# Decoder block on one core: one unrolled list of timed steps, experts on pairs of units, and normalising and masking off VectorE

### What is the reference?

```python
x = layernorm(x + attn(x))      # 16 heads of 8, softmax over 512 keys, own residual, layer norm with gamma and beta
x = layernorm(x + xattn(x, ctx))  # 16 heads, 77 keys, only the 32 largest scores of each row are kept, softmax over them
x = layernorm(x + ffn(x))       # 8 experts of 512 hidden, the best two of each token
# ffn, per expert e, with comb[t, e] the gate's weight of token t (0 for all but two experts):
h = silu(xt @ w1[e]) * (xt @ w3[e])
out = out + comb[:, e:e + 1] * (h @ w2[e])
```

### What was edited?

The hardware loop and the tables of positions go. All steps of all units are written into one list with a time each, the list is sorted by these times, and every engine walks the sorted list once. The times only set the order of the work on each engine; the waits are still semaphores. The experts of units 2 to 7 run on pairs of units, so their matmuls have 512 columns; those of units 0 and 1 stay at 256. Normalising moves from VectorE to ScalarE, with a scale and a shift that GpSimd computes. The mask of the selection, one VectorE instruction before, becomes a Relu on ScalarE and a multiplication on GpSimd. The split of the row maxima (now two bf16 parts instead of three), the gate's arithmetic and the whole scaling of the experts' input go to GpSimd. Exponentials, the exponentials of the selection and the Silu of the experts are each steps of their own in the list.

```diff
-def prologue(): ...
-def body(b, back=0): ...
-def epilogue(): ...
+GROUPS = ((0,), (1,), (2, 3), (4, 5), (6, 7))
+LEAD = 100
+SLOT = 92
+START = (0, 22) + tuple(LEAD + SLOT * n for n in range(NU - 2))
+END = LEAD + SLOT * (NU - 2)
+EXPS = (22, 52) + tuple(t + 24 for t in START[2:])
+FFN = ((171, 275), (278, 416), (422, 600), (606, END + 86), (END + 90, END + 172))
+def tensor_free(t):
+    return within(t, 0.5, 0.5, 0.2, 0.55, 0.9)
+def plan():
+    def self_attention(u):
+        for i in range(MT):
+            t = START[u] + MAX_GAP[u] * i
+            put(t, "max", u, i)
+            put(t + 0.9, "vmax", u, i)
...
+        for i in range(MT):
+            t = EXPS[u] + EXP_GAP[u] * i
+            put(t, "exp", u, i)
+            put(t + 0.6, "pexp", u, i)
+            if i % 4 == 3:
+                put(t + 3.8, "value", u, i // 4)
...
+    def experts(g):
+        t0, t1 = FFN[g]
+        places = spread(t0, t1, [1] * (TILES[g] + 3), tensor_free)
...
+        for n in range(TILES[g]):
+            for dt, name in ((0, "w1"), (0.7, "silu"), (0.9, "w3"), (1.6, "h3"), (2, "hid")):
+                put(places[n] + dt, name, g, n)
+            put(0.8 * places[n + 2] + 0.2 * places[n + 3], "down", g, n)
...
+    return [step[2:] for step in sorted(steps)]
...
-            with eng.Fori(2, B) as b:
-                walk(body(b), body(b, 1))
...
+            for name, x, i in steps:
...
+                    for k in range(FC // per):
+                        last = mm(dst[:, k * size:(k + 1) * size], w[:, e, (c0 + k) * P:(c0 + k + 1) * P], src, start=True, stop=True)
...
-                    last = v.tensor_scalar(dst[:, t, :], hres[:, t, :], mv[:, t, 0:1], rstd[:, t:t + 1], ALU.subtract, ALU.mult)
+                    last = copy(dst[:, t, :], hres[:, ln, t, :], scale=rstd[:, ln, t:t + 1], bias=shift[:, ln, t:t + 1])
...
-                            v.scalar_tensor_tensor(Ec[:, rows, :].rearrange("p a b -> p (a b)"),
-                                                   Sc[:, x.par, rows, :].rearrange("p a b -> p (a b)"), TAKEN,
-                                                   Ec[:, rows, :].rearrange("p a b -> p (a b)"), ALU.is_equal,
-                                                   ALU.mult).then_inc(s["masked"], 1)
+                elif name == "taken":
+                    act.wait_ge(s["select_step"], 56 * nth(x, i, G))
...
+                    nc.scalar.activation(part, part, ACT.Relu, scale=2.0 / TAKEN, bias=minus_one[:, :]).then_inc(s["marked"], 1)
+                elif name == "mask":
...
+                    tt(Ec[:, rows, :], Ec[:, rows, :], Sc[:, x % 2, rows, :], ALU.mult).then_inc(s["masked"], 1)
...
+                elif name == "silu":
+                    n = TILE0[x] + i
+                    act.wait_ge(s["h1_ready"], n + 1)
+                    ge(act, "hidden_done", n - 1)
+                    nc.scalar.activation(sg[:, n % 2, :], bank_of("w1", x, i)[:, :], ACT.Silu).then_inc(s["h1_done"], 1)
```

More of the change, by code:

```diff
@@ L61 @@
 NET = 8
-NF = E * FC // 2
 NST = PARTS * PARTS
+LN1, LN2, LN3, LN4 = range(4)
+GROUPS = ((0,), (1,), (2, 3), (4, 5), (6, 7))
+GROUP_OF = [next(g for g, us in enumerate(GROUPS) if u in us) for u in range(NU)]
+TILES = [16 * len(us) for us in GROUPS]
+TILE0 = [sum(TILES[:g]) for g in range(len(GROUPS) + 1)]
 def head(g, j):
     return 8 * (g // 2) + 2 * j + g % 2
[L71 to L90, removed]
@@ L93, in at @@
[L93 to L115, removed]
-    steps = []
[L117 to L120, removed]
@@ L123, in named @@
[L123 to L147, removed]
@@ L160 @@
[L160 to L203, removed]
@@ L206, in schedule_rest @@
[L206 to L215, removed]
@@ L241 @@
[L241 to L264, removed]
-        spread(numbered(left, "select_value", 0, G), later(END_VALUE[0])),
-        spread(named(left, *JOINS), END_JOIN[0]),
-        spread(named(last, "first_value") + numbered(last, "first_max", 0, G), END_FIRST),
-        spread(numbered(last, "select", 0, 4 * G), END_SELECT[1]),
-        spread(numbered(last, "select_turn", 0, G), END_VALUE[1]),
-        spread(numbered(last, "select_value", 0, G), later(END_VALUE[1])),
-        spread(named(last, *JOINS), END_JOIN[1]))
-    return [step for place in sorted(beside) for step in beside[place]]
@@ L304, in banks_filled, with slot, nth, per_expert @@
-def banks_filled(name):
-    return RING_READ[name][0] if name in RING_READ else 0
-def ring_places(steps, start):
-    places = []
-    for name, x, i in steps:
-        places.append(start)
-        start += banks_filled(name)
-    return places, start
+def slot(u):
+    return u % 4
+def nth(u, i=0, per=1, inc=1):
+    return (u * per + i + 1) * inc
+def per_expert(g):
+    return TILES[g] // E
+LEAD = 100
+SLOT = 92
+START = (0, 22) + tuple(LEAD + SLOT * n for n in range(NU - 2))
+END = LEAD + SLOT * (NU - 2)
@@ new lines @@
+MAX_GAP = (0.7, 0.7) + (0.95,) * 6
+EXPS = (22, 52) + tuple(t + 24 for t in START[2:])
+EXP_GAP = (0.8, 0.8) + (0.95,) * 6
+VALUED = tuple(EXPS[u] + EXP_GAP[u] * MT + 3.8 for u in range(NU))
+SCORED = tuple(t + 47 for t in VALUED)
+CROSSED = (START[2] + 38,) + tuple(t + 12 for t in START[3:]) + (END + 6, END + 58)
+CROSS = tuple(max((SCORED[u], CROSSED[u - 1])[:u + 1]) for u in range(NU))
+JOINED = tuple(t + 6 for t in CROSSED)
+FFN = ((171, 275), (278, 416), (422, 600), (606, END + 86), (END + 90, END + 172))
@@ new lines, in within, with vector_free, spread @@
+def within(t, ramp, max_phase, value_phase, rest, end):
+    if t < LEAD or t >= END:
+        return ramp if t < LEAD else end
+    offset = (t - LEAD) % SLOT
+    return max_phase if offset < 25 else value_phase if offset < 60 else rest
+def tensor_free(t):
+    return within(t, 0.5, 0.5, 0.2, 0.55, 0.9)
+def vector_free(t):
+    return within(t, 1.0, 0.3, 0.9 if (t - LEAD) % SLOT > 31 else 0.3, 0.85, 1.0)
+def spread(t0, t1, costs, free):
+    grid = 0.25
+    share = [free(t0 + grid * n) * grid for n in range(int((t1 - t0) / grid))]
+    scale, places, work, n, passed = sum(share) / sum(costs), [], 0.0, 0, 0.0
+    for cost in costs:
+        while n < len(share) - 1 and passed + share[n] < work * scale:
+            passed += share[n]
+            n += 1
+        places.append(t0 + grid * n)
+        work += cost
+    return places + [t1]
@@ new lines, in plan, with put, prepare, tail @@
+def plan():
+    steps = []
+    def put(t, name, u, i=0):
+        steps.append((t, len(steps), name, u, i))
+    def prepare(b, t, late):
+        for dt, name in ((0, "load"), (10, "xp"), (11.5, "pturn"), (12.5, "xpt"), (14, "pproj"), (15, "kqf"), (17, "kqrest"),
+                         (19, "kqmid"), (20, "kqlow"), (20.2, "ve"), (20.5, "kqmove"), (late, "xpb")):
+            put(t + dt, name, b)
+    def self_attention(u):
[3 more added lines that the diff above has]
+            put(t + 0.9, "vmax", u, i)
+            if i % HT == HT - 1:
+                for dt, name in ((1.5, "split"), (4.5, "mturn"), (5.5, "mrow"), (6, "mmove")):
+                    put(t + dt, name, u, i // HT)
+        for i in range(MT):
[4 more added lines that the diff above has]
+                put(t + 3.8, "value", u, i // 4)
+    def tail(u):
+        v = VALUED[u]
+        for dt, name in ((0, "ot"), (1.2, "flip"), (3, "on"), (5, "back"), (6.5, "ont"), (8, "proj"), (10, "res"), (12.5, "rs1"),
+                         (14.5, "n1"), (16, "mid"), (20, "st2"), (22, "rs2"), (24, "n2"), (26, "turn"), (27, "x1t"), (28, "x1b"),
+                         (29, "query"), (30, "qf"), (32, "qrest"), (34, "qmid"), (35.5, "qlow"), (35.7, "qmove")):
+            put(v + (dt if u else 0.8 * dt), name, u)
+        q = v + (40 if u else 33)
+        for n in range(8):
+            put(q + 0.7 * n, "score", u, n)
+            put(q + 1 + 0.7 * n, "sc", u, n)
+        put(START[u] + 4, "xuload", u)
+        put(START[u] + 12, "xub", u)
+    def cross(u):
+        put(JOINED[u - 1] if u else CROSS[u] - 4, "vcu", u)
+        works = [("first", g) for g in range(2)] + [("select", r) for r in range(4)]
+        for g in range(1, G):
+            works += [("select", 4 * g)] + ([("first", g + 1)] if g + 1 < G else [])
+            works += [("select", 4 * g + r) for r in range(1, 4)]
+        cost = [1.2 if name == "first" else 1.7 if i % 4 == 3 else 2.8 for name, i in works]
+        places = spread(CROSS[u], CROSSED[u], cost, vector_free)
+        free = VALUED[u + 1] + 1.5 if 0 < u < NU - 1 else 0
+        for (name, i), begin, t in zip(works, places, places[1:]):
+            put(begin, name, u, i)
+            if name == "first":
+                put(t, "less", u, i)
+                put(t + 1.5, "efirst", u, i)
+            elif i % 4 == 3:
+                g = i // 4
+                put(t, "taken", u, g)
+                put(t + 1, "mask", u, g)
+                free = max(t + 3, free)
+                for k in range(2):
+                    put(free + 0.7 * k, "wturn", u, 2 * g + k)
```

(204 more changed lines are left out.)

1095 lines of the change are left out of this document (453 added, 642 removed).

### Where does the old version spend its time?

The page is one execution under the profiler, slowest core; times in us unless marked ns, Lnnn a source line. Parts: engine busy times, 40 slices in busy tenths (PEclk is TensorE's granted clock), DMA queues, the critical chain, the costliest instruction groups (busy, mean ns, idle before and its releaser), DMA issues. The chain is left out here.

```text
span 1020.0 us, 16351 instructions
## 1 busy us (share of the span) xinstructions
PE 754.3 (74%) x4590; PEld 513.7 (50%) x4590; DVE 690.5 (68%) x3925; ACT 471.4 (46%) x922; POOL 312.7 (31%) x302
## 2 busy tenths in 40 slices
PE   3077394168888887398888878299888888869897
PEld 2013232134566455274666446175566556658786
DVE  4071499548995899168985879258994899598300
ACT  2006163126634764147633754146734674555453
POOL 5000113102242426033332416124242415434443
PEclk8559577567998999598988879798988999899999
DMA  4536202520010005500010003500001001100000
GB/s 99 58 35 255 23 3 47 64 33 8 1 15 10 7 22 59 63 2 12 1 19 7 8 24 42 67 13 13 1 3 22 7 2 14 12 6 1 0 6 6
DMA packets 31525, 27.79 MB, mean 27 GB/s; under 512 B 2196, under 2 KB 30792, under 8 KB 31048
## 3 DMA queue, kind: packets, MB, share of 16 engines
q1 hardware_dynamic: 31431, 26.71, 16.7%
HBM read 10.59 MB, written 1.05 MB: 11 GB/s over the span
## 5 line engine op out<-in xcount | busy, mean ns | idle before, releaser
L1060 DVE TENSOR_REDUCE nmax<-bank 128x1 f32<-128x512 f32 x256 | 166.1, 684 | 168.6 <-PE bank L623 167.8
L992 POOL TENSOR_TENSOR hh<-xe_mem 128x512 f32<-128x512 f32 x128 | 163.0, 1275 | 351.1 <-ACT xe_mem L768 345.9
L623 PE MATMUL bank<-KS,QS 96*128 96x512 bf16 x256 | 113.1, 477 | 95.4 <-DMA QS<-kq_p 90.8
L1115 DVE MATCH_REPLACE8 Sc<-top_next,Sc 128x77 f32<-128x77 f32 x768 | 160.8, 221 | 0.0
L768 ACT ACTIVATE xe_mem<-bank 128x512 f32<-128x512 f32 x128 | 76.3, 596 | 154.9 <-PE bank L747 154.7
L753 PE MATMUL bank<-hh,w_sb 128*128 128x256 f32 x512 | 139.6, 397 | 10.6 <-POOL hh L992 10.6
L747 PE MATMUL bank<-x2T,w_sb 128*128 128x256 f32 x512 | 141.9, 402 | 4.7 <-issue 3.3
L747 PE MATMUL bank<-xeT,w_sb 128*128 128x256 f32 x512 | 137.3, 392 | 0.0
L814 ACT ACTIVATE pool_mem<-bank 128x512 f32<-128x512 f32 x192 | 105.9, 624 | 28.7 <-PE bank L639 20.3
L753 PEld LDWEIGHTS bank<-hh,w_sb 128*128 128x128 f32 x512 | 99.0, 199 | 34.7 <-POOL hh L992 15.9
L1120 DVE MAX8 top_next<-Sc 128x8 f32<-128x77 f32 x768 | 116.1, 223 | 0.0
(11 more groups left out here) (129 smaller groups left out, 960.4 us busy)
## 6 DMA issues: line engine op xcount, KB each, us to landing
w_sb<-in_w SPq DMA_DIRECT2D x3, 2048.0 KB, 13.5
KS<-kq_p SPq DMA_DIRECT2D x36, 128.0 KB
QS<-kq_p SPq DMA_DIRECT2D x36, 128.0 KB
pool_mem<-qc_p SPq DMA_DIRECT2D x72, 64.0 KB
pool_mem<-in_x SPq DMA_DIRECT2D x4, 256.0 KB, 3.0
pool_mem<-in_pe SPq DMA_DIRECT2D x4, 256.0 KB, 3.3
xu<-in_x SPq DMA_DIRECT2D x8, 128.0 KB, 11.7
out<-yT SPq DMA_DIRECT2D x8, 128.0 KB, 1.8
```

Of the source, the lines that this page charges most:

```text
L623: mm(bank_in_turn(place, name, x, i)[:, :], QS[0:KR, head(g, j), q0:q0 + P], KS[0:KR, head(g, j), :], start=True, stop=True).then_inc(s["s ...
L992: tt(hh[:, i % 2, :], sg[:, i % 2, :], h3s[:, i % 2, :], ALU.mult).then_inc(s["hidden_done"], 1)
L1060: v.tensor_reduce(nmax[:, g, j, t:t + 1], ring[place % RING][:, :], AX.X, ALU.max, negate=True).then_inc(s["maxed"], 1)
L1115: v.match_replace(tile, top, tile, TAKEN).then_inc(s["select_step"], 1)
```

### What were the times without the change?

| what | value |
|---|---|
| median of 3 runs | 1030.24 us (1028.14 to 1032.11) |
| span of the profiled execution | 1020.0 us |
| mean granted clock of TensorE in it | 0.851 of full speed |
| PE busy | 754.3 us, 74% |
| DVE busy | 690.5 us, 68% |
| ACT busy | 471.4 us, 46% |
| POOL busy | 312.7 us, 31% |
| instructions | 16351 |

### Faster or slower?

The edit cost 5.8% of the run time.

The changed kernel takes 1088.07 us (median of 4 runs, 1081.25 to 1091.33), the kernel before beside it 1030.87 us (1028.14 to 1032.11). The ratio is 1.0578 with a 95% interval of 1.0503 to 1.0653: slower by 5.8%, outside the predicted range and on the other side. In the two profiled executions the span grew from 1020.0 to 1089.3 us, by 69.3 us. That is 12 us more than the 57 us between the medians: in every execution of the changed kernel and its variants the device time is about 2 us above the span, and not some 10, so the profiled execution of the kernel before took an estimated 1022 us, 9 less than its median, and that of the changed kernel, at 1091.08 us, 3 more.

What follows compares the result with a forecast made beforehand. The prediction took no single engine to bound the kernel, but the pace at which units follow each other. Pace and ramp savings gave 1030 - 55 - 40 = 935 us, with the end unchanged; range 880 to 1010 us.

Steps and rivals of the forecast that it cites:

- A pace near 96 us, 55 us saved: Units 2 to 7: one unit per 96 us instead of 107, as VectorE's work falls to 74 us; saves 55 us.
- The end stays near 275 us: After unit 7's start: still 275 us, the last pair's experts being twice as long but nothing else left out.
- The ramp from 160 to 120 us, 40 us saved: Unit 0 to unit 2: starting unit 1's maxima during unit 0 and filling the ramp saves 40 us.
- 512 columns: I give them nothing: Experts' wider matmuls on TensorE: same columns moved, weight loads already overlapped, so no gain.
- The way to slower: ScalarE: if most of 128 Silu tiles cost two table loads, some 250 us more, ending near 1070; slower given 0.15.

### Why was the prediction wrong?

The changed kernel took 1088.07 us, 57 more than the kernel before, where 95 fewer were forecast. The main cause of the slower time is that the pairs hold back the experts: an expert tile is 2.6 us of TensorE, a unit has 16 of them, and unit 6's wait for unit 7's join, those of units 2 and 4 for their partners. With all experts on single units, each listed after its own join, the kernel took 1038.88 us, 1.3% over the kernel before instead of 5.8%. With the same single units listed as late as the pairs it took 1065.89 us, 4.3% over. So about 3.0 of the 5.8 per cent are shown to be when the experts run; the 1.5 between pairs and equally late single units are not clear of the noise. The loss is seen directly in what is left between the last unit's gate and the end of the span: 32 tiles and 104.7 us with pairs, 17 tiles and 60.4 us before, 16 tiles and 60.0 us with single units.

That is why it got slower, not why the forecast gain stayed away. The largest error of the forecast is the pace of the units. The table gives, in us, when the first matmul of units 2 and 7 starts, the mean time of a unit between them, the last unit's gate and the end, each from one execution:

| kernel | unit 2 | unit 7 | pace | last gate | end |
|---|---|---|---|---|---|
| before | 208.5 | 747.6 | 107.8 | 959.6 | 1020.0 |
| changed | 184.0 | 773.8 | 118.0 | 984.6 | 1089.3 |
| last pair split | 185.2 | 773.5 | 117.7 | 1005.4 | 1064.4 |
| single units, each after its own join | 188.3 | 780.1 | 118.4 | 982.1 | 1042.1 |
| single units, as late as the pairs | 184.3 | 754.0 | 113.9 | 958.0 | 1062.4 |
| masking and normalising back on VectorE | 183.4 | 763.8 | 116.1 | 972.1 | 1074.4 |
| Relu for the experts' Silu | 186.1 | 749.7 | 112.7 | 950.1 | 1055.0 |
| no stacking transfers after the first batch | 153.5 | 708.5 | 111.0 | 912.7 | 1017.2 |

Point by point:

- "A pace near 96 us, 55 us saved". This is the step that failed by most: the five units took 51 us more, an error of 106 us. The pace was worked out from busy times: VectorE down from 86 to 74 us a unit, TensorE at 84 to 94. VectorE did lose 106 us, and the pace became 118 us. The total of VectorE's busy time did not set it, as one run shows: with masking and normalising put back on VectorE it was busy for 639.0 instead of 584.6 us, and the kernel took 1076.54 us, with an interval (1.0415 to 1.0611) that overlaps that of the changed one (1.0503 to 1.0653). What the runs show in its place is when the work could run. Some 40 of the 51 us lie between the openings of units 2 and 3, which are 117 us apart where they were 77 before. VectorE was idle ahead of unit 2 and had the work to do behind it: it did 52 us of work between the openings of units 0 and 2, against 100 before, and then 107 us of these 117, against 65 of 77. The windows between the openings of units 2 and 3 (PE, PEld, DVE, ACT, POOL busy, then clock), before and after:

```profile
208.50:285.40 76.90, 62.79 (x418) 37.09 (x419) 64.59 (x376) 40.75 (x83) 17.02 (x17) 0.82 0.05 10
184.00:301.20 117.20, 79.19 (x469) 45.55 (x470) 106.66 (x764) 55.93 (x107) 39.08 (x57) 0.70 0.03 7
```

  Two other things have a price in the pace. Without the transfers that stack the keys and queries of batches 1 to 3 the kernel took 1012.04 us, 68 us less by the ratios, but the pace only fell to 111 us, and units 2 and 3 stayed 117 us apart. With Relu in place of Silu, and so without table loads, it fell to 112.7. TensorE waited 90.8 us for the transfers before, of which 53 were behind unit 0's opening, and 120.0 us after, of which 83 were. That row stood in the page before, as the largest idle time of any matmul line, and the sum did not use it. No run brought the pace below that of the kernel before.
- "The end stays near 275 us" from the opening of unit 7. The prediction saw that the last pair's experts are twice as long, and then set against it that nothing else was left out. The end took 1089.3 - 773.8 = 315.5 us, 43 more than before, and all of that lies behind the last gate. Work behind the last join has next to nothing beside it: 15 more tiles at 2.6 us are 39 us. For the time against the kernel before this is the main loss, for the forecast the second largest error.
- "The ramp from 160 to 120 us, 40 us saved". The direction was right and the size half: by the first matmuls of units 0 and 2 the ramp went from 152 to 130 us. The timeline of VectorE in the changed kernel shows what stood in the way:

```profile
152.06 1.22 DVE L1028 MAX8 top_next<-Sc 128x8 f32<-128x77 f32 x8
184.69 0.69 DVE L985 TENSOR_REDUCE nmax<-bank 128x1 f32<-128x512 f32 x1 [31.41 <-PE bank L505]
```

  The windows of all engines up to unit 2's opening, the last 55 us before the change and the last 32 after it (columns as above):

```profile
153.50:208.50 55.00, 16.12 (x109) 9.87 (x100) 38.43 (x290) 11.65 (x23) 12.63 (x14) 0.63 0.46 57
```

```profile
152.00:184.00 32.00, 0.00 (x0) 0.00 (x0) 1.28 (x9) 0.00 (x0) 0.00 (x0) 0.50 0.57 62
```

  Unit 0's selection stands behind unit 2's first row maximum in VectorE's queue, and this waits for transfers. VectorE idles for 31.4 us with selection ready, and that selection follows the first maxima. No other engine works in these 32 us either; in the kernel before VectorE did 38 us of work in its last 55 us ahead of unit 2. The list of times has the keys in place when unit 2 opens; on the chip they were not. Without these transfers unit 2 opened 97 us after unit 0, and the selection came behind that opening as well: 109 us of VectorE's work between units 2 and 3. A list with the selection ahead of unit 2's first maximum was not run.
- "512 columns: I give them nothing". The matmuls cost the same per column: three of 512 columns took 2.6 us a tile at the end (two instructions of 0.43 us each), as six of 256 did. Whether pairs cost something by the width remains open, since the intervals of pairs and of equally late single units overlap.
- The way to slower. The prediction gave the table loads some 250 us of ScalarE, about 750 busy, and an end near 1070 us; 250 on top of the 471 us before make 721, and the 1070 was not worked out. The time came close to it by luck, for another reason in the main. There were 56 loads of 1.283 us instead of 18 (the prediction counted 17), and ScalarE was busy for 554 us. With Relu in place of Silu, one load was left and the kernel took 1060.75 us, 2.1% of the kernel before less: a real cost, less than half of the loss. The Trainium skill, on the page "ScalarE: Activation LUTs", section "Rules for kernel authors", says to do all the work of one table set before changing to another; the trace agrees, with 72 us of loads where the kernel before had 23.

What stays open: what holds the units from 3 to 7 at 118 us each, as in the kernel before (116). Without table loads they took 112 us, without the stacking transfers 109; the two together, single units without table loads, and the kernel before without the transfers were not run, so these prices cannot be added up. TensorE's lower clock is not separated either: at 0.829 instead of 0.851 it was busy for 17 us more, in stretches as the one above (0.70 instead of 0.82). And the times in the table come from one execution of each kernel, while executions of the changed kernel alone differ by 10 us.

### What carries over to other kernels?

Before you group work to make larger instructions, ask when the last member of a group is ready: a group that waits for it moves work to the end, where nothing hides it, and the count of tiles behind the last join tells its price. When no engine is busy for more than three quarters of the span, read each stretch by itself: which wait ends last there, and whether an engine that is idle in one stretch has to do the same work in the next. Here 106 us less work on VectorE gained nothing, since it was 91% busy between the openings of two units after it had idled ahead of them. An order built from assumed times is only as good as they are: a step listed before its data is there stopped, for 31.4 us here, all that stood behind it in that engine's queue.

### What did the runs show of the hardware?

The stacking transfers are slow for their size. At the turnover into the last batch, 18 transfers of 128 KB, each into eight partitions, were issued from 616.3 to 636.9 us, and the first matmul that waited for them started at 658.3 us: 18 x 128 KB, 2.36 MB, in 42 us, an estimated 56 GB/s; a later set of transfers, issued from 639.3 us, shared the last part of it, and the window from 616.3 to 658.3 us shows 60 GB/s in all. The load of 2 MB of expert weights landed in 13.9 us, an estimated 151 GB/s.
